# The start of a two-layer graph network kernel: weights in the order k, q, v, o, W1, and a written-out order of steps up to the third slot

### What is the reference?

```python
# x: (128, 128, 512), adj: (128, 128, 128)
h = relu(layernorm(x))
q, k, v = h @ Wq.T + bq, h @ Wk.T + bk, h @ Wv.T + bv       # 8 heads of 64
p = softmax((q @ k.T) * 64**-0.5 * (2 * adj))
x = x + (p @ v) @ Wo.T + bo
h = relu(layernorm(x))
Wh = h @ W
e = leaky_relu(Wh @ a[:512] + (Wh @ a[512:]).T, 0.2)
att = softmax(where(adj > 0.5, e, -9e15), axis=1)
x = x + elu(att @ Wh)
```

### What was edited?

The weights come in the order k, q, v, o, W1. Slots -5 to 2 are no longer generated from the slot list: each engine has a function `ramp` with an order of its own for the steps of the weights and of the first batches. The steps themselves stay, cut finer (`high_parts(j, i)`, `low_parts(j, i)`, `scale_of`, `turn_largest`, `wo_bv`, `bias_rows`); the rows of the largest values get a place each in the `ps_whh` bank. `scores_mask` has a further wait, in the loop too. From slot 3 on the lists are those of before. Cut to its core (GpSimd's list and parts of those of the sync engine and ScalarE are left out):

```diff
-MATRICES = "kvqo1"
+MATRICES = "kqvo1"
 TURNS = 4
-FIRST_SLOT, LOOP_SLOT = -5, 8
+RAMP, LOOP_SLOT = 3, 8
...
-            def run(self, slot, before=None):
-                for t in range(FIRST_SLOT, LOOP_SLOT):
-                    if before:
-                        before(t)
+            def run(self, ramp, slot):
+                ramp()
+                for t in range(RAMP, LOOP_SLOT):
...
-        SPREAD = {-4: (0,), -3: (1,), -2: (2,), -1: (3,), 1: (4,)}
-        SPLIT = {-3: (0,), -2: (1, 2), 0: (3,), 1: (4,)}
...
-            return ps_wh[:, 0:3 * P] if j == 0 else ps_wh[:, 0:P]
+            return (ps_wh[:, 0:3 * P], ps_wh[:, 3 * P:4 * P], ps_wh[:, 0:P], ps_wh[:, P:2 * P], ps_wh[:, 2 * P:3 * P])[j]
...
-                w = (WkT, WvT, WqT, WoT, W1)[j]
+                w = (WkT, WqT, WvT, WoT, W1)[j]
...
+            def ramp():
+                load_w(0)
+                load_x_norm(0)
+                load_adj(0)
+                load_x_res(0)
+                load_bias_columns()
+                load_a()
+                load_x_norm(1)
+                load_w(1)
+                load_x_norm(2)
+                load_w(2)
+                h1_split(0)
+                turn_h1(0)
+                load_adj(1)
+                load_x_norm(3)
+                load_adj(2)
+                h1_split(1)
+                turn_h1(1)
+                load_w(3)
+                load_adj(3)
+                x_norm_used(0)
+                load_x_norm(4)
...
+            def ramp():
+                turn_largest(0)
+                turn_largest(1)
+                pair_turned(-2)
+                project_qk(-2, 0, qk_a_psum, qk_a_made)
+                project_qk(-2, 2, qk_b_psum, qk_b_made)
+                turn_largest(2)
+                wo_bv()
+                pair_turned(-1)
+                project_qk(-1, 2, qk_b_psum, qk_b_made)
+                project_qk(-1, 0, qk_a_psum, qk_a_made)
+                pair_turned(0)
+                project_qk(0, 2, qk_b_psum, qk_b_made)
+                turn_largest(3)
+                project_qk(0, 0, qk_a_psum, qk_a_made)
+                scores(0)
+                values(0, edges_of=-1)
+                pair_turned(1)
+                project_qk(1, 2, qk_b_psum, qk_b_made)
+                scores(1)
+                values(1, edges_of=-1)
+                project_qk(1, 0, qk_a_psum, qk_a_made)
+                values(2, edges_of=-1)
+                turn_largest(4)
+                pair_turned(2)
+                project_qk(2, 2, qk_b_psum, qk_b_made)
+                project_qk(2, 0, qk_a_psum, qk_a_made)
+                scores(2)
+                context(0, h_of=-1)
+                values(3, edges_of=-1)
+                o_product(0)
+                values(4, edges_of=-1)
...
-                        pe.wait_ge(w_lo_part, W_PARTS * (1, 3)[t + 2])
+                        pe.wait_ge(w_lo_part, W_PARTS * (1, 2)[t + 2])
...
-                        pe.wait_ge(w_lo_part, W_PARTS * 2)
+                        pe.wait_ge(w_lo_part, W_PARTS * 3)
...
+            def ramp():
+                norm_1(0)
+                norm_1_high(0)
+                high_parts(0, 0)
+                norm_1(1)
+                norm_1_high(1)
+                high_parts(0, 1)
+                high_parts(1, 0)
+                norm_1(2)
+                norm_1_high(2)
+                high_parts(1, 1)
+                evacuate_qk(-2, 0, qk_a_psum, qk_a_lo_made, qk_a_made)
+                norm_1(3)
+                norm_1_high(3)
+                evacuate_qk(-2, 2, qk_b_psum, qk_b_lo_made, qk_b_made)
+                evacuate_qk(-1, 2, qk_b_psum, qk_b_lo_made, qk_b_made)
+                high_parts(2, 0)
...
-            def spread(j):
+            def scale_of(j):
                 dve.wait_ge(largest_turned, j + 1)
...
+                power_of_two(j, largest[:, 1, j:j + 1]).then_inc(scales_made, 1)
+                dve.wait_ge(scales_made, j + 1)
...
+                    if u >= 2:
+                        dve.wait_ge(p_lo_made, n(2 * (u - 1), 2 * TURNS))
...
+            def ramp():
+                norm_1_stats(0)
+                norm_1_stats_done(0)
+                variance(0, 0, aggr1, var1)
+                magnitude(0)
+                norm_1_stats(1)
+                shifted(0, 0, rstd1, shift1, h1_made)
+                barred_pairs(0)
+                norm_1_stats_done(1)
+                variance(1, 0, aggr1, var1)
+                scale_of(0)
+                h1_low(0)
+                shifted(1, 0, rstd1, shift1, h1_made)
+                undo_factors(0)
+                magnitude(1)
+                h1_low(1)
+                norm_1_stats(2)
+                low_parts(0, 0)
+                norm_1_stats_done(2)
+                variance(2, 0, aggr1, var1)
+                low_parts(0, 1)
+                scale_of(1)
+                norm_1_stats(3)
+                shifted(2, 0, rstd1, shift1, h1_made)
+                undo_factors(1)
+                norm_1_stats_done(3)
+                variance(3, 0, aggr1, var1)
+                magnitude(2)
+                h1_low(2)
+                shifted(3, 0, rstd1, shift1, h1_made)
+                low_parts(1, 0)
+                high_part(-2, 0, qk_a_made, qk_a_hi_made)
+                low_parts(1, 1)
+                norm_1_stats(4)
+                h1_low(3)
+                norm_1_stats_done(4)
+                variance(4, 0, aggr1, var1)
+                high_part(-2, 2, qk_b_made, qk_b_hi_made)
+                scale_of(2)
+                barred_pairs(1)
+                norm_1_stats(5)
+                magnitude(3)
+                high_part(-1, 2, qk_b_made, qk_b_hi_made)
+                shifted(4, 0, rstd1, shift1, h1_made)
+                low_parts(2, 0)
+                norm_1_stats_done(5)
+                variance(5, 0, aggr1, var1)
+                high_part(-1, 0, qk_a_made, qk_a_hi_made)
+                scale_of(3)
+                low_parts(2, 1)
+                h1_low(4)
+                norm_1_stats(6)
+                shifted(5, 0, rstd1, shift1, h1_made)
+                scores_mask(0)
+                norm_1_stats_done(6)
+                variance(6, 0, aggr1, var1)
+                scores_max(0)
+                high_part(0, 2, qk_b_made, qk_b_hi_made)
+                values_low(0)
+                high_part(0, 0, qk_a_made, qk_a_hi_made)
+                magnitude(4)
+                row_inverse(0)
+                bias_rows()
+                h1_low(5)
+                shifted(6, 0, rstd1, shift1, h1_made)
+                values_low(1)
+                scores_mask(1)
+                undo_factors(3)
+                scores_max(1)
+                high_part(1, 2, qk_b_made, qk_b_hi_made)
+                barred_pairs(2)
+                norm_1_stats(7)
+                high_part(1, 0, qk_a_made, qk_a_hi_made)
+                scale_of(4)
+                low_parts(3, 0)
+                norm_1_stats_done(7)
+                variance(7, 0, aggr1, var1)
+                row_inverse(1)
+                values_low(2)
+                low_parts(3, 1)
+                scores_mask(2)
+                context_low(0)
+                scores_max(2)
+                high_part(2, 0, qk_a_made, qk_a_hi_made)
+                high_part(2, 2, qk_b_made, qk_b_hi_made)
+                values_low(3)
+                undo_factors(4)
+                residual(0)
+                norm_2_stats(0)
+                shifted(7, 0, rstd1, shift1, h1_made)
+                norm_2_stats_done(0)
+                variance(0, 1, aggr2, var2)
+                low_parts(4, 0)
+                row_inverse(2)
+                shifted(0, 1, rstd2, shift2, h2_made)
+                h1_low(6)
+                low_parts(4, 1)
+                values_low(4)
...
-            n.run(slot, before)
+            n.run(ramp, slot)
```

More of the change, by code:

```diff
@@ L292, in load_w, with load_bias_columns, load_bo, load_a @@
                     sp.wait_ge(w_lo_part, W_PARTS * (j - 2))
-                w = (WkT, WvT, WqT, WoT, W1)[j]
+                w = (WkT, WqT, WvT, WoT, W1)[j]
                 sp.dma_start(w_raw[:, j % 3].rearrange("p c e -> p (c e)"), w).then_inc(w_in[j], 16)
[L296 to L312, removed]
+            def load_bias_columns():
+                sp.dma_start(b_col[:], bias_columns.rearrange("p (b c) -> p b c", b=3)).then_inc(bias_columns_in, 16)
+            def load_bo():
+                sp.dma_start(bo_row[:], bo.rearrange("(a d) -> a d", a=1).to_broadcast([P, E])).then_inc(wo_bias_in, 16)
+            def load_a():
+                for half in range(2):
+                    sp.dma_start(a_row[:, half], a[half * E:(half + 1) * E].rearrange("d a -> a d").to_broadcast([P, E]))\
+                      .then_inc(a_in, 16)
+            def x_norm_used(u):
+                sp.wait_ge(h1_made, u + 1)
+            def h1T_used(u):
+                sp.wait_ge(v_psum, u - 3)
+                sp.wait_ge(qk_a_psum, u // 2 * 2 - 2)
```

(156 more changed lines are left out.)

### What does the profiler show before the change?

How to read it: one execution, slowest core, us unless ns; L and a number is a source line. 1 busy time by engine, 2 the same in 40 slices (tenths; PEclk the granted TensorE clock), 3 DMA queues, 4 the chain that set the end, 5 groups by cost and what they waited for, 6 DMA issues and landing times.

```text
span 2084.9 us, 54364 instructions
## 1 busy us (share of the span) xinstructions
PE 2011.3 (96%) x17551; PEld 1287.5 (62%) x17551; DVE 1821.6 (87%) x4152; ACT 1644.8 (79%) x4491; POOL 1404.1 (67%) x1417
## 2 busy tenths in 40 slices
PE   5899999999999999999999999999999999999974
PEld 3566666666666666666666666666666666666641
DVE  8788988988988989889889889889899899898873
ACT  4688888888888888888888888888888888888762
POOL 2666767767767767767667677677677676676661
PEclk9999999999999999999999999999999999999996
DMA  5456555455555554554454554555555555545541
GB/s 179 98 112 136 113 121 131 118 121 125 119 121 124 119 128 117 119 133 113 120 134 113 122 130 119 121 125 119 123 122 119 128 117 120 134 112 123 109 90 44
DMA packets 611642, 249.91 MB, mean 120 GB/s; under 512 B 545040, under 2 KB 561424, under 8 KB 610960
## 3 DMA queue, kind: packets, MB, share of 16 engines
q1 hardware_dynamic: 611600, 249.39, 50.7%
HBM read 81.53 MB, written 33.55 MB: 55 GB/s over the span
## 4 chain that ended last, share of the span: by engine, by line
PE 95%; DVE 2%; issue 1%; DMA 1%; ACT 1%; POOL 0%; SPq 0%; POOLq 0%; ACTq 0%; DVEq 0%
PE ps_qk_a L505 5%; PE ps_o L505 5%; PE ps_qk_a L506 5%; PE ps_qk_a L508 5%; PE ps_whh L505 5%; PE ps_whh L506 5%; PE ps_whh L508 5%; PE ps_qk_b L505 5%; PE ps_o L506 5%; PE ps_qk_b L506 5%; PE ps_qk_b L508 5%; PE ps_o L508 5%; PE ps_v_edge L505 5%; PE ps_v_edge L506 5%; PE ps_v_edge L508 5%; PE ps_scores L547 5%
## 5 line engine op out<-in xcount | busy, mean ns | idle before, releaser
L454 POOL TENSOR_TENSOR rstd<-var_eps,minus_half 128x1 f32<-128x1 f32 x128 | 70.7, 552 | 579.0 <-DVE var_eps L902 579.0
L717 ACT ACTIVATE probs<-probs,neg_max 128x128 f32<-128x128 f32 x1024 | 398.4, 390 | 15.5 <-DVE neg_max L944 14.1
L446 POOL TENSOR_TENSOR p_parts<-probs,p_parts 128x512 f16<-128x512 f32 x256 | 351.9, 1375 | 1.5 <-ACT p_parts L742 1.3
L404 POOL TENSOR_TENSOR qk_lo<-qk,qk_hi 128x512 f16<-128x512 f32 x256 | 296.5, 1158 | 9.9 <-DVE qk_hi L895 9.9
L926 DVE CUSTOM_DVE_ANT_0 scrap<-ps_whh,a_row,undo 128x512 f32<-128x512 f32 x256 | 192.2, 751 | 125.8 <-ACT wh_hi L733 121.2
L433 POOL TENSOR_TENSOR probs<-probs,row_inv_scaled 128x512 f32<-128x512 f32 x256 | 273.5, 1068 | 2.8 <-DVE row_inv_scaled L1000 2.8
L733 ACT ACTIVATE wh_hi<-ps_whh 128x512 f16<-128x512 f32 x128 | 76.5, 598 | 228.8 <-PE ps_ctx_hout L508 227.4
L885 DVE TENSOR_TENSOR h_parts<-h,h_parts 128x512 f16<-128x512 f32 x256 | 192.6, 752 | 11.1 <-DVE stats L950 5.9
L505 PE MATMUL ps_o<-woT_lo,ctxT_hi 128*128 128x512 f16 x512 | 196.0, 383 | 6.0 <-DVE ctxT_lo L887 6.0
L505 PE MATMUL ps_whh<-w1T_lo,h2T 128*128 128x512 f16 x512 | 195.3, 381 | 6.6 <-DMA h2T<-h_parts 6.6
L506 PE MATMUL ps_o<-woT_hi,ctxT_lo 128*128 128x512 f16 x512 | 195.8, 382 | 0.0
(11 more groups left out here) (132 smaller groups left out, 6237.2 us busy)
## 6 DMA issues: line engine op xcount, KB each, us to landing
x_norm<-in_x SPq DMA_DIRECT2D x128, 256.0 KB, 3.0
x_res<-in_x SPq DMA_DIRECT2D x128, 256.0 KB, 2.8
out<-y SPq DMA_DIRECT2D x128, 256.0 KB, 2.2
adj_sb<-in_adj SPq DMA_DIRECT2D x128, 64.0 KB, 1.7
h1T<-h_parts SPq DMA_TRANSPOSE x128, 3.1
pT<-p_parts SPq DMA_TRANSPOSE x128, 4.5
h2T<-h_parts SPq DMA_TRANSPOSE x128, 3.4
w_raw<-in_WkT SPq DMA_DIRECT2D x1, 1024.0 KB, 4.9
```

The costliest lines, as they stand in the source:

```text
L404: nc.gpsimd.tensor_tensor(qk_lo[at], qk[:, f0:f0 + 2], qk_hi[at], ALU.subtract).then_inc(done, 1)
L446: nc.gpsimd.tensor_tensor(p_parts[:, 1, heads], probs[:, u % 2, heads], p_parts[:, 0, heads], ALU.subtract).then_inc(p_lo_made, 1)
L717: ins = nc.scalar.activation(probs[:, u % 2, h], probs[:, u % 2, h], ACT.Exp, bias=neg_max[:, u % 2, h:h + 1], accum_out=row_sum[:, u % 2, ...
```

### What were the times without the change?

| | |
|---|---|
| time, median of 3 runs | 2091.39 us (2089.25 to 2091.68) |
| the profiled execution's own time | 2086.68 us |
| its span | 2084.9 us |
| PE (TensorE matmul) busy | 2011.3 us, 96% |
| DVE (VectorE) busy | 1821.6 us, 87% |
| ACT (ScalarE) busy | 1644.8 us, 79% |
| POOL (GpSimd) busy | 1404.1 us, 67% |

### What happened to the run time?

New time over old: 0.9943, so faster.

| | before | after |
|---|---|---|
| median of the first comparison (4 runs each) | 2091.53 us (2089.25 to 2091.83) | 2079.19 us (2078.63 to 2079.81) |
| the profiled execution's own time | 2086.68 us | 2078.63 us |
| its span | 2084.9 us | 2076.8 us |

The ratio of after to before is 0.9943, 95% interval 0.9926 to 0.9961. The medians differ by 12.3 us, the two profiled executions by only 8.1 us; that is taken up in the experiments.

What follows compares the result with a forecast made beforehand. TensorE was taken to bound the kernel, leaving only its idle or slowly clocked time in the first 90 us to win. Terms -3, -7, -1.6 and +2.5 summed to about -9 us: 2082 us, range 2076 to 2089.

Steps and rivals of the forecast that it cites:

- the added wait in the mask: Loop, each slot: the one changed wait, forecast to be long met; if it bites in each slot, about 2098 us.
- The start: First projections start after K alone, TensorE near 21 instead of 24 us: -3 us.
- only the third matrix held the first product: Start of the kernel before: first product waits until the third matrix's largest-value transpose at 23.51 us, 7.34 us idle.
- The standstill and its clock: TensorE's gap from 63.30 to 71.30 us shrinks, about -7 us; the slow clock after it goes, -1.6 us.
- The new waits: Ramp: VectorE is nearly full and the products wait for it in pieces, +2.5 us.
- the way to the other side: Slots 3 to 6: TensorE pays for softmax and h2 work left undone at handover; about 2098 us, slower 0.06.

### Why the forecast held, and which of its terms were off

- **What bounds the kernel, and where.** The forecast said that TensorE is busy without a gap through the loop, so that only its idle or slowly clocked time in the first 90 us could be won. That is right: the last Q projection starts 7.53 us earlier than before (1971.98 for 1979.51 us), and the K projection of slot 4 already started 7.52 us earlier (92.29 for 99.81). From the one product to the other both traces take 1,879.7 us, so the added wait in the mask cost nothing there; in a second trace of the changed kernel this stretch took 0.7 us more. A batch takes 15.54 us in the loop, a little less than the 15.7 us that the forecast named. The times, 2079.19 for 2091.53 us in the first comparison and 2080.66 for 2088.22 us in a later one, lie 12.3 and 7.6 us apart; forecast were about 9.

- **The main cause** is that TensorE's one long standstill is gone: with the slow clock behind it, it makes 9.5 of the 11.5 us that the trace wins up to the ramp's end. Before, TensorE stood still for 8.0 us at 63.3 us and then ran the next half projection in 4.25 instead of 2.71 us at a granted clock of 0.63. It waited for the transposed h1 of batch 5, whose low part stood on VectorE behind W1's split and batch 1's mask and maximum. The new list has it at 52.94 instead of 67.04 us, and the product that needs it starts without a wait. Shown by putting that one step (with the shift of the next batch) 5.4 us later in the changed kernel: 4.38 us of standstill came back at the same place, the next half projection took 4.28 us at a granted clock of 0.60, and the time rose to 2085.39 us, 4.7 to 6.2 us more than the changed kernel's two medians. The last Q projection starts 4.33 us later.

- **It is not the weight order.** Taking q before V with the old lists otherwise unchanged took 2091.90 us against 2089.69 before (ratio 1.0014, 1.0004 to 1.0023), with a standstill of 9.0 us. What the order is worth within the new lists was not tried apart.

- **One step alone wins a part.** With the old lists and W1's split merely one slot later the kernel took 2085.05 us, 4.6 us less than before on the same chip. The standstill fell to 3.0 us, but waits of 2.8 and 2.1 us appeared in slots 2 and 3, since now the context's low part stood behind the split; in the traces the K projection of slot 4 came only 0.97 us earlier. The rest goes along with the granted clock (0.988 or 0.989 in all ten runs, mostly 0.985 before). The changed kernel spreads the splits in halves among the other steps: from 24 to 84 us VectorE was idle for 1.3 us, before for 11.8 us.

- **The start was over-sized: 3 us forecast, 1.90 us measured.** The forecast let K's low parts end and the second batch be turned near 20 us. K's low parts ended at 22.11 us. One reason is in the load order: with K's matrix first, VectorE's first step on batch 0 waited for its x until 6.40 us, before until 3.52 us. And the forecast left out how long the transposed batch takes to land: after, issued at 18.93 us, it came 3.0 us later; before, issued at 19.71 us, it took 4.4 us, to about 24.1 us, so the forecast's reading that only the third matrix held the first product (24.16 us) back was incomplete. That each us counts is shown by the run in which the first product waited for V's largest value again: it started 5.95 us later, and the last Q projection 5.62 us later; 2085.43 us.

- **The standstill and its clock were sized right.** Forecast were 7 and 1.6 us. The trace of before holds 8.0 us of standstill, a second gap of 0.9 us and 1.5 us of slow restart, and none of the three is in the trace after.

- **The new waits were under-sized: 2.5 us forecast, about 5.1 us measured, 3.4 of waits and 1.7 of slow clock behind the last of them.** Before slot 3 they are 0.9 us (0.52 us ahead of the first o product, 0.37 us ahead of the fifth V product, each from start to start). The rest is in slot 3, which the forecast named only as the way to the other side: the o product waits 2.32 us for the context's low part, which stands behind the last half of W1's split and its neighbours, and in the traced execution it then took 4.29 instead of 2.59 us at a granted clock of 0.60. So 11.54 us are won up to the ramp's end, and 4.0 us are given back in slot 3. In another execution of the same kernel the wait of 2.31 us was there, and the o product after it took 2.60 us.

- **The sum, and some luck.** With the sizes that the trace gives, the forecast's terms come to 1.9 + 8.9 + 1.5 - 5.1 = 7.2 us, close to the 7.5 us seen at the last Q projection and under the 9 forecast. The 12.3 us of the first comparison hold some 5 us that are in no term; that the forecast lies between the two comparisons is in part luck.

- **What stays open.** The two traces differ by 8.1 us, the medians by 7.6 to 12.3 us. The kernel before varies by up to 7.5 us on one chip, and slower runs have a lower mean granted clock (0.984 at 2092.3 us, 0.987 at 2087.4 us), while all nine runs of the changed kernel are at 0.988. That the changed kernel loses less because its waits are short fits this, and so does the run with one step put back: with a standstill of 4.4 us, seven of its ten runs were at 0.986 or 0.987. It is argued, not shown, since no slower run of before was traced. The traces also differ where no change was made: from the last Q projection to the end the same steps took 104.6 to 107.2 us.

### What carries over to other kernels?

Where the engine that bounds the loop also waits in the prologue, its idle time there is paid once and, here, nearly in full (a start 5.95 us later left 5.62 us at the end of the loop); find the last step that releases it, and see what stands ahead of that step in the in-order list of the other engine. One-off work such as splitting weights goes in small pieces between the steps that somebody waits for, just early enough for its own use; moved as a block, it moved part of the wait here. Check the first slots behind the ramp too: an engine that hands over a backlog there gives back part of the gain. Compare such kernels by the start of a late product too, for their last stretch, which no edit touched, varied by 2.6 us.

### What did the runs show of the hardware?

TensorE's clock after the same wait can differ between executions. After the same wait of 2.3 us in slot 3 the o product took 4.29 us in one execution of the changed kernel (granted clock 0.60) and 2.60 us in another (granted clock 1.00). At the start the first half projection took 3.93 us in one and 5.07 us in the other, 2.62 us at full pace. The Trainium skill, page "TensorE: Matmul & The Clock Gate", Part 1, says that the number of slow matmuls at the start differs between runs of one kernel; these traces agree.

The windows do not show the slow start as a lower clock. Of the changed kernel, the first products and, below them, the window of the whole half projection:

```profile
23.06 0.42 PE L602 MATMUL ps_qk_a<-h1T,wkT_hi 128*128 128x256 f16 x1
23.28 0.42 PE L603 MATMUL ps_qk_a<-h1T,wkT_lo 128*128 128x256 f16 x1
...
25.21 0.27 PE L603 MATMUL ps_qk_a<-h1T,wkT_lo 128*128 128x256 f16 x1
25.32 0.27 PE L602 MATMUL ps_qk_a<-h1T,wkT_hi 128*128 128x256 f16 x1
```

```profile
22.26:26.19 3.93, 3.93 (x24) 3.01 (x25) 3.52 (x16) 3.24 (x4) 0.81 (x2) 1.00 0.72 265
```

The same products start 0.22 us apart at first and 0.11 us apart two microseconds later, the pace of 1.2 and of 2.4 GHz for 256 columns, while the granted clock reads 1.00 throughout. After a wait in the middle of the run it did read lower (0.54 to 0.63). So a start at half pace is found from the distance between products, not from that column.
